# Row sums over four column tiles, stacked projections, and softmax sums from ScalarE

## The diff under test

`weigh` writes its products in turn to four (`rel`) or two (`pk`) stripes of output partitions, each stripe its own sum, and the projections `wout` and `wo` are stacked so that one product adds the stripes. `mix` writes a group of 16 tokens as four stripes of 32 partitions, with weights of 32 columns in place of 128. The column of ones is gone: ScalarE's exponentials add up their own rows, and VectorE adds the up to three partial sums in `heads_sum`. `wo` fills one bank in place of two. A region of PSUM is set to zero at the start, and two fills with ones are gone. The diff, cut to its core:

```diff
-        band = [sb(f"band{i}", [P, GROUP, P]) for i in range(2)]
+        band = [sb(f"band{i}", [P, GROUP + 1, 4 * H2]) for i in range(2)]
...
-                    seen = None
+                    seen, ways = None, 4 if kind == "rel" else 2
+                    wide = P // ways
...
-                        w = DH1 + 1 if kind == "rel" else DH2 + 1
-                        last = pe.matmul(bank[0:w, 0:P], val, probsT[:, j * P:(j + 1) * P],
-                                         start=(m == 0), stop=(m + 1 == len(tiles)))
+                        o = m % ways * wide
+                        last = pe.matmul(bank[o:o + (DH1 if kind == "rel" else DH2), 0:P], val, probsT[:, j * P:(j + 1) * P],
+                                         start=(m < ways), stop=(m + ways >= len(tiles)))
...
-                    for k in range(GROUP):
-                        own_at = (P - H2) * (k + 1)
-                        last = pe.matmul(bank[:, 0:P], wide[:, own_at:own_at + P], rows[n % RING][:, k, :],
-                                         start=(k == 0), stop=(k + 1 == GROUP))
+                    width = 4 * H2
+                    for k in range(4):
+                        for i in range(GROUP // 4):
+                            s = 4 * i + k
+                            own_at = width * (s + 1) - H2 * (k + 1)
+                            last = pe.matmul(bank[width * i:width * (i + 1), 0:P], wide[:, own_at:own_at + width],
+                                             rows[n % RING][:, s, :], start=(k == 0), stop=(k == 3))
...
-                    for half in range(2):
-                        bank = turned_bank(("wo", t, half))
-                        for h in range(H2 // 2):
-                            last = pe.matmul(bank[:, h * (D + 1):(h + 1) * (D + 1)], raw2[:, half * 4 + h, :],
-                                             wo[:, half * 4 + h, :], start=True, stop=True)
-                        last.then_inc(turned, 1)
+                    bank = turned_bank(("wo", t))
+                    n = DH2 if t % NT == 0 else P
+                    for h in range(H2):
+                        last = pe.matmul(bank[:, h * D:(h + 1) * D], raw2[0:n, h, :], wo[0:n, h, :], start=True, stop=True)
+                    last.then_inc(turned, 1)
...
+                        total = sum1[:, u[2], g:g + 1] if u[0] == "rel" else sum2[:, u[2], g:g + 1]
                         act.activation(probs[i][:, g * BANK:g * BANK + w], S_ps[:, bank * BANK:bank * BANK + w], ACT.Exp,
-                                       bias=rowmax[:, i:i + 1]).then_inc(freed["act"], 1)
+                                       bias=rowmax[:, i:i + 1], accum_out=total).then_inc(freed["act"], 1)
...
-                        for half in range(2):
-                            copy_bank(step + (half,), pko[:, 4 * half:4 * half + 4, :].rearrange("p h d -> p (h d)"), n=4 * (D + 1))
+                        copy_bank(step, pko[:].rearrange("p h d -> p (h d)"))
...
+            dve.memset(ps[:, 4 * BANK:7 * BANK], 0.0)
+            dve.drain()
...
+                    dve.tensor_reduce(inv[:], sums, AX.X, ALU.add)
+                    dve.drain()
+                    dve.reciprocal(inv[:], inv[:])
+                    dve.drain()
```

More of the change, by code:

```diff
@@ L212, in __init__ @@
                 turned(("pkT", step[1]))
-            elif kind == "wo":
-                for half in range(2):
-                    turned(step + (half,))
-            elif kind in ("q", "wout", "xT", "index", "turnv", "mix", "mixT"):
+            elif kind in ("q", "wo", "wout", "xT", "index", "turnv", "mix", "mixT"):
                 turned(step)
@@ L249, in program @@
         h0 = [sb(f"h0{i}", [P, D]) for i in range(2)]
-        v1 = sb("v1", [P, NT, H1, DH1 + 1])
+        v1 = sb("v1", [P, NT, H1, DH1])
         kT = sb("kT", [P, H2 // 2, S + P])
         vT = sb("vT", [P, H2 // 2, P])
-        v2 = sb("v2", [P, NT, H2 // 2, 2, DH2 + 1])
+        v2 = sb("v2", [P, NT, H2 // 2, 2, DH2])
         union = sb("union", [P, 16384])
@@ L267, in program @@
         qfeat = union[:, 14336:15872]
-        wq2 = sb("wq2", [D, P]); wk2 = sb("wk2", [D, P]); wv = sb("wv", [D, D]); wout = sb("wout", [DH1 + 1, H1, D + 1])
+        wq2 = sb("wq2", [D, P]); wk2 = sb("wk2", [D, P]); wv = sb("wv", [D, D]); wout = sb("wout", [P, H1, D])
         wpos = sb("wpos", [D, 2, H1, D])
@@ L272, in program @@
         bv = sb("bv", [P, D]); bout = sb("bout", [P, D]); gamma = sb("gamma", [P, D]); beta = sb("beta", [P, D])
-        wqf = sb("wqf", [D, H2 * DH2]); wpk = sb("wpk", [D, 2 * H2 * DKEY]); wo = sb("wo", [DH2 + 1, H2, D + 1])
+        wqf = sb("wqf", [D, H2 * DH2]); wpk = sb("wpk", [D, 2 * H2 * DKEY]); wo = sb("wo", [P, H2, D])
         keys = sb("keys", [P, 4, 4 * NKEY])
@@ L283, in program @@
         h0s = kT[:, 0, 768:1536].rearrange("p (t d) -> p t d", t=NT)
-        vst = sim[:].rearrange("p l k -> p (l k)")[:, 0:NT * H1 * (DH1 + 1)].rearrange("p (t h d) -> p t h d", t=NT, h=H1)
+        vst = sim[:].rearrange("p l k -> p (l k)")[:, 0:NT * H1 * DH1].rearrange("p (t h d) -> p t h d", t=NT, h=H1)
         kst = kT[D:P, 2, 0:S]
@@ L294, in program @@
         rowmax = sb("rowmax", [P, 2]); rowpart = sb("rowpart", [P, 2, 3])
-        raw1 = sb("raw1", [DH1 + 1, H1, P]); inv1 = sb("inv1", [P, H1])
-        raw2 = sb("raw2", [DH2 + 1, H2, P]); inv2 = sb("inv2", [P, H2])
+        raw1 = sb("raw1", [P, H1, P]); inv1 = sb("inv1", [P, H1]); sum1 = sb("sum1", [P, H1, 3])
+        raw2 = sb("raw2", [P, H2, P]); inv2 = sb("inv2", [P, H2]); sum2 = sb("sum2", [P, H2, 3])
         x2T = sb("x2T", [D, P])
-        relo = sb("relo", [P, H1, D + 1]); pko = sb("pko", [P, H2, D + 1]); tl_o = sb("tl_o", [P, D])
+        relo = sb("relo", [P, H1, D]); pko = sb("pko", [P, H2, D]); tl_o = sb("tl_o", [P, D])
         wtok = pko[:].rearrange("p h d -> p (h d)")[:, 0:PATCH // 2 * D].rearrange("p (a d) -> p a d", d=D)
@@ L340, in program @@
         k_dram = nc.dram_tensor("k_scratch", (D, B * S), F32, kind="Internal").ap()
-        v_dram = nc.dram_tensor("v_scratch", (B * S, H1 * (DH1 + 1)), F32, kind="Internal").ap()
+        v_dram = nc.dram_tensor("v_scratch", (B * S, H1 * DH1), F32, kind="Internal").ap()
         scratch = nc.dram_tensor("wtok_scratch", (PATCH, C, D), F32, kind="Internal").ap()
@@ L629, in project @@
                     for h in range(H1):
-                        last = pe.matmul(bank[:, h * (D + 1):(h + 1) * (D + 1)], raw1[:, h, :], wout[:, h, :],
-                                         start=True, stop=True)
+                        last = pe.matmul(bank[:, h * D:(h + 1) * D], raw1[:, h, :], wout[:, h, :], start=True, stop=True)
                     last.then_inc(turned, 1)
@@ L763, in keep_output @@
                     kind, t, h = u
-                    w = DH1 + 1 if kind == "rel" else DH2 + 1
                     dst = raw1[:, h, :] if kind == "rel" else raw2[:, h, :]
-                    act.activation(dst, bank_of(("out", u))[0:w, 0:P], ACT.Copy).then_inc(turned_kept, 1)
+                    act.activation(dst, bank_of(("out", u))[:, 0:P], ACT.Copy).then_inc(turned_kept, 1)
                 def copy_bank(key, dst, rows=P, n=BANK, func=ACT.Copy, **kw):
@@ L799, in keep_values @@
                 def keep_values(t):
-                    act.activation(v2[:, t % NT, :, :, 0:DH2],
+                    act.activation(v2[:, t % NT],
                                    bank_of(("turnv", t)).rearrange("p (q e d) -> p q e d", q=H2 // 2, e=2),
@@ L816, in walk_act @@
                     elif kind == "wout":
-                        copy_bank(step, relo[:].rearrange("p h d -> p (h d)"), n=H1 * (D + 1))
+                        copy_bank(step, relo[:].rearrange("p h d -> p (h d)"), n=H1 * D)
                     elif kind == "xT":
@@ L889, in _ @@
             dve.sem_inc(rows_free, RING)
-            dve.memset(vst, 1.0)
             for i in range(2):
@@ L911, in _ @@
             dve.tensor_copy(iota_ps, iota[:])
-            dve.memset(v2[:, :, :, :, DH2:DH2 + 1], 1.0)
             dve.drain()
@@ L966, in greatest, with heads_sum @@
                     ins.then_inc(max_ready, 1)
-                def heads_sum(o, inv, n, dst):
-                    dve.reciprocal(inv[:], o[:, :, D])
+                def heads_sum(o, sums, inv, n, dst):
+                    dve.tensor_reduce(inv[:], sums, AX.X, ALU.add)
                     dve.drain()
-                    dve.tensor_tensor(o[:, :, 0:D], o[:, :, 0:D], inv[:].unsqueeze(2).broadcast_to([P, n, D]), ALU.mult)
+                    dve.reciprocal(inv[:], inv[:])
                     dve.drain()
-                    dve.tensor_reduce(dst, o[:, :, 0:D].rearrange("p h d -> p d h"), AX.X, ALU.add)
+                    dve.tensor_tensor(o[:], o[:], inv[:].unsqueeze(2).broadcast_to([P, n, D]), ALU.mult)
+                    dve.drain()
+                    dve.tensor_reduce(dst, o[:].rearrange("p h d -> p d h"), AX.X, ALU.add)
                     dve.drain()
@@ L978, in after_attention @@
```

(21 more changed lines are left out.)

## The computation

```
h = h + rel_attention(layernorm(h))            # softmax(score) @ v, @ Wout
x = layernorm(h)
kv_scores, ind = product_key_top16(x)          # 16 table rows per token and head, softmax weights
k = einsum('bnhk,bnhkd->bnhd', kv_scores, keys_table[ind])
v = einsum('bnhk,bnhkd->bnhd', kv_scores, values_table[ind])
attn = softmax(causal(q @ k.T))
h = h + (attn @ v).reshape(b, n, 512) @ Wo
```

## Baseline

| what | value |
|---|---|
| median of 3 runs | 8289.56 us (8286.84 to 8292.79) |
| profiled execution | 8288.14 us, span 8286.4 us |
| busy: TensorE | 5748.3 us (69%) |
| busy: VectorE | 4012.9 us (48%) |
| busy: ScalarE | 2264.8 us (27%) |
| busy: GpSimd | 5852.4 us (71%) |
| granted TensorE clock, mean | 0.827 |
| chain that ended last | GpSimd 70%, issue 23%, TensorE 4%, VectorE 2% |

### One profiled run, no edit

One profiled execution on the slowest core, in us unless ns is written; L12 is line 12 of the kernel. 1 busy time (PEld: TensorE's weight loads), 2 busy tenths in 40 slices (PEclk: granted clock), 3 DMA queues, 4 the chain that ended last, 5 costly groups with the idle time before them and its releaser, 6 DMA issues.

```text
span 8286.4 us, 119159 instructions
## 1 busy us (share of the span) xinstructions
PE 5748.3 (69%) x34664; PEld 4614.3 (56%) x34664; DVE 4012.9 (48%) x15661; ACT 2264.8 (27%) x6026; POOL 5852.4 (71%) x6165
## 2 busy tenths in 40 slices
PE   4656666777787666677878566767888656677757
PEld 1345555556665555556666555555666545566545
DVE  2364454454555444455555444555555454455522
ACT  0122222223332222233333222222333222222213
POOL 0047777777777777777777777777777777777774
PEclk8777778888888787888888778888889877888878
DMA  5112222222222222222222222222222222222221
GB/s 111 22 34 54 55 54 55 55 55 58 54 54 56 54 54 55 55 55 59 55 55 55 55 54 54 55 54 55 58 55 55 54 55 54 54 54 54 53 53 34
DMA packets 236241, 451.25 MB, mean 54 GB/s; under 512 B 127971, under 2 KB 131828, under 8 KB 235061
## 3 DMA queue, kind: packets, MB, share of 16 engines
q0 software_dynamic: 198176, 409.44, 19.5%
q1 hardware_dynamic: 37430, 34.05, 1.9%
HBM read 434.86 MB, written 8.23 MB: 53 GB/s over the span
## 4 chain that ended last, share of the span: by engine, by line
POOL 70%; issue 23%; PE 4%; DVE 2%; DMA 0%; POOLq 0%; SPq 0%; ACT 0%; DVEq 0%; ACTq 0%
POOL union L464 70%; PE ps L491 1%; PE ps L604 1%; PE ps L589 0%; DMA union<-in_x 0%; PE ps L567 0%; PE ps L513 0%; PE ps L509 0%; PE ps L578 0%; POOLq L460 0%; PE ps L475 0%; PE ps L504 0%; SPq L364 0%; DVE stat L857 0%; DVE stat L865 0%
## 5 line engine op out<-in xcount | busy, mean ns | idle before, releaser
L464 POOL DMA_INDIRECT union<-in_kv,index x6144 | 5838.6, 950 | 2034.7 <-issue 2034.7
L676 PE MATMUL ps<-union,band 128*128 128x128 f32 x12288 | 2011.3, 340 | 2053.9 <-DMA union<-in_kv,index 1867.7
L676 PEld LDWEIGHTS ps<-union,band 128*128 128x128 f32 x12288 | 1949.4, 253 | 2130.7 <-issue 2129.3
L604 PE MATMUL ps<-union,v 128*65 128x128 f32 (+1 forms) x9600 | 1170.8, 276 | 57.4 <-ACT vT L797 38.5
L604 PEld LDWEIGHTS ps<-union,v 128*65 128x65 f32 (+1 forms) x9600 | 995.4, 120 | 158.3 <-ACT vT L797 44.0
L760 ACT ACTIVATE union<-ps 128x512 f32<-128x512 f32 (+3 forms) x1344 | 678.2, 551 | 1323.6 <-PE ps L589 1318.2
L752 ACT ACTIVATE union<-ps,rowmax 128x512 f32<-128x512 f32 (+3 forms) x1344 | 780.6, 650 | 549.2 <-DVE rowmax L965 346.8
L787 ACT ACTIVATE union<-ps 128x128 f32<-128x128 f32 x384 | 106.4, 277 | 2837.0 <-PE ps L676 2837.0
L946 DVE COPY_PREDICATED ps<-upper,ps 128x128 f32<-128x128 int32 x192 | 56.4, 294 | 1666.9 <-PE ps L567 1666.9
L961 DVE TENSOR_REDUCE rowpart<-ps 128x1 f32<-128x512 f32 (+3 forms) x1216 | 734.2, 644 | 62.1 <-PE ps L578 22.5
L578 PE MATMUL ps<-kT,q2T 64*128 64x512 f32 (+3 forms) x1536 | 673.1, 562 | 124.4 <-DVE scratch_v L926 117.0
(11 more groups left out here) (143 smaller groups left out, 4722.8 us busy)
## 6 DMA issues: line engine op xcount, KB each, us to landing
union<-in_kv,index POOLq DMA_INDIRECT x6144
union<-in_x SPq DMA_DIRECT2D x4, 2048.0 KB, 13.2
union<-in_x SPq DMA_DIRECT2D x4, 1920.0 KB, 21.7
rot<-in_c_rot SPq DMA_DIRECT2D x48, 128.0 KB, 2.7
v_scratch<-sim POOLq DMA_DIRECT2D x4, 408.0 KB, 5.1
v<-v_scratch SPq DMA_DIRECT2D x4, 408.0 KB, 5.7
xt<-xT_scratch SPq DMA_DIRECT2D x48, 32.2 KB, 2.6
h_scratch<-kT POOLq DMA_DIRECT2D x4, 384.0 KB, 12.7
```

The lines of the kernel that those rows point to most:

```text
L464: pool.indirect_dma_start(rows[n % RING][:, s, :], None, a["kv"], bass.IndirectOffsetOnAxis(index[t % 2][:, token:token + 1], 0),).then_in ...
L604: last = pe.matmul(bank[0:w, 0:P], val, probsT[:, j * P:(j + 1) * P], start=(m == 0), stop=(m + 1 == len(tiles)))
L676: last = pe.matmul(bank[:, 0:P], wide[:, own_at:own_at + P], rows[n % RING][:, k, :], start=(k == 0), stop=(k + 1 == GROUP))
```

## A guess before measuring

The prediction took GpSimd's gathers to bound the kernel, with only opening and tail able to change. It summed 3.5 (last mix) + 9.6 (pk weigh) - 0.6 (give-back) + 8 (opening) = 20.5 us off 8289.6: 8269 us, between 8257 and 8285.

## On the chip

New time over old: 0.9973, so close to no change.

| what | before | after |
|---|---|---|
| median | 8289.19 us (8286.84 to 8293.03, 7 runs) | 8265.38 us (8263.71 to 8270.53, 7 runs) |
| ratio of the times | | 0.9973 (95% interval 0.9961 to 0.9984) |
| span of the profiled execution | 8286.4 us | 8263.7 us |
| first scores product of the opening | 355.66 us | 353.86 us |
| from there to the first gather's start | 141.33 us | 136.21 us |

The ratio says 0.27% faster; the medians differ by 23.8 us. A sequence has 1536 positions (1024 tokens and 512 of text, and not 1152 in all): four of them make the 6144 gathers, one for each position, and a row of 1536 has the 12 blocks of 128 that `weigh` multiplies.

What follows compares the result with a forecast made beforehand.

Steps and rivals of the forecast that it cites:

- The kernel is bound by GpSimd's gathers, and only the ends can change: Whole kernel: 6144 gathers of 950 ns set the pace; only the opening before 496.99 us and the 79.6 us tail can change.
- a faster TensorE moves nothing there: Gather stretch, 7709.8 us at 1.255 us a step: rows come free in time, so faster TensorE work gains nothing.
- Weigh in the tail, 1.2 us off each of eight pk heads, 9.6 us in all: Tail: two column tiles would halve each head's 2.71 us if fully overlapped; weight loads leave 1.2 us off, 9.6 in all.
- The last mix, 3.5 us off, as full weight loads set its 6.18 us: Tail, last group's 16 products at 386 ns: 32 columns of weights and four column tiles bring 2 to 3 us.
- Reduction and wide copy give back 0.6 us: The extra reduction in heads_sum and one wide copy of pko cost about 0.6 us.
- The opening, 7 us for the first four rel heads and 1 us for the next four: Before the first index: four ways may save 1.7 us a head; DVE's search limits the second four; 8 us counted.
- The strongest way to the other side: Tail: no column tile overlap, lower clock; eight heads' weigh, 21.7 us, takes half as long again; about 8300 us; slower given 0.03.

## Looking back

### Why the prediction was right, and where its steps missed

The main cause of the gain is the weighted sum of the values (`weigh`) over column tiles: with it alone put back into one column tile the kernel took 8292.0 us, where the changed kernel takes 8265.38 us and the kernel before 8289.19 us. The forecast was 20.5 us off, to 8269 us; the medians moved by 23.8 us.

- **The kernel is bound by GpSimd's gathers, and only the ends can change.** Right in the main: TensorE's busy time fell by 1312.7 us and the time by 23.8. But "a faster TensorE moves nothing there" failed: the stretch from the first gather to the last fell from 7709.81 to 7702.95 us. A gather that starts while VectorE runs a product or sum of two SBUF operands waits for it, by up to 1.0 us. In the changed kernel these waits are 7.1 us shorter. Most of that is one operation, the multiplication of the table attention's output: its median start moved from 0.95 to 0.24 us into a gather's 1.25 us slot, and its waits fell from 9.6 to 3.0 us in all. That it sets single waits was shown by delaying it by about 0.9 us: its waits rose to 8.5 us, though the stretch stayed at 7703.41 us, as other waits shrank. With the mix alone put back to 128 columns of weights the stretch was 7710.61 us and the time 8274.99 us, but there it was another operation, the addition into the features, that waited longer (24.0 us against 18.6). Which part of the change moved the multiplication stays open.
- **Weigh in the tail, 1.2 us off each of eight pk heads, 9.6 us in all.** Right: 2.71 became 1.46 us, a head went from 6.94 to 5.69 us, and from the second head's scores to the end of the last head's sum it took 45.99 us in place of 55.06, 9.1 us less. Two column tiles gave 1.86 times, and the four of a rel head 2.72 / 0.78 = 3.5 times. The Trainium skill, "TensorE: Matmul & The Clock Gate", section "Measured speedup vs the span model", gives 2.38 times for three column tiles of 32 columns of weights and 512 moving columns. No run here has three tiles or that shape; both figures above are for 128 moving columns.
- **The last mix, 3.5 us off, as full weight loads set its 6.18 us.** The size was near (4.21 us), the reason was wrong, and the gain was mostly paid back. At a granted clock of 1.00 the same 16 products of the kernel before took 3.81 us, 238 ns each: the 6.18 us were the slow clock's. It stood at 0.50 when the last mix began, in both kernels, after TensorE had waited for gathers. Before, the long mix ran through the slow clock and the output projection behind it had the full clock; after, the mix is over in 1.97 us and the projection and the scores behind it run slow: 11.48 us in place of 8.47 from the mix's end to the second head's scores. With 17 idle products that kept TensorE busy to within 1 us of the mix, the mix took 1.11 us, the projection 1.76 in place of 3.31, the way to the second head's scores 8.99 us, and the tail 66.72 in place of 70.68 us. With the mix alone put back the tail was 71.12 us: the shorter mix is worth 0.4 us there.
- **Reduction and wide copy give back 0.6 us.** Mis-sized: from the end of the last pk head's sum to the end of the kernel it took 8.4 us in place of 7.2, and 0.5 us more are lost behind the last mix. In the 1.2 us the copy and the reduction themselves are 0.46 us; why the last addition starts 0.35 us later, and why 0.4 us more pass behind it, stays open.
- **The opening, 7 us for the first four rel heads and 1 us for the next four.** Mis-sized: 5.12 us in place of 8. (The first gather came 6.92 us earlier, but 1.80 us of that lie ahead of the attention and vary from kernel to kernel.) The first four heads gave 2.50 us. Weigh went from 2.72 to 0.78 us, but a head only from 7.26 to 6.13 us, as the ring of scores (3.27 us), first transposes (0.45), three copies by ScalarE (1.57) and the next exponential (0.67) sets the pace once weigh is short; and the second head's scores took 4.28 us in place of 2.59 at the lower clock. That loss of 1.7 us is not the code's: with equal code and the full clock at that place the opening took 134.05 us, 7.3 us less than before. The next four heads went from 28.60 to 25.16 us, 3.44 us. The chain does run through VectorE's searches there (422.0 to 437.5 us), but they left more room than the 1 us that was forecast.
- **ScalarE's added accumulator reads**, for which the forecast had no term, cost little on the path: there are 1344 of 209 ns, but with the sums left out the tail was only 0.39 us shorter.
- **The strongest way to the other side, column tiles that don't overlap and a lower clock that makes the eight heads' weigh half as long again,** did not come. The tiles overlap, and the heads' weigh ran at 1.46 us with the clock at 1.00. The mean granted clock did fall, from 0.827 to 0.707, and cost 2.5 us behind the last mix.

That the total came so near is in part luck. In the profiled executions the two ends gave 6.5 us less than forecast (8.92 in place of 12.5 in the tail, 5.12 in place of 8 in the opening), and 8.66 us without a term in the forecast more than made up for it: 6.86 in the gather stretch and 1.80 ahead of the attention.

### What to carry to other kernels

Where another engine's queue sets the pace, price a faster engine only at the ends, and then look for the ring that takes over when its step is short: here 1.94 us less in a step gave 1.13 us a head. Ahead of a burst that follows a wait, ask which work will meet the slow clock: here 4.21 us off the first piece shortened the tail by 0.4 us, as the slow clock passed to the next pieces. And check whether gathers issued by GpSimd start while VectorE runs a product of two SBUF operands: the phase between them was worth 6.86 of the 22.7 us here.

### What was not expected of the hardware

- A gather that starts during a VectorE product with both operands in SBUF takes up to 2.0 us in place of 0.94, and one under way isn't held up; 28 to 40 us of long gathers stood in each of the profiled stretches of 7.7 ms.
- The clock follows the work ahead of a burst closely enough to be moved by a few products. With 14 idle products, whose last ended at 8194.4 us, the last mix at 8197.9 us met a clock of 0.50; with 17, whose last ended 0.94 us ahead of it, the mix met 1.00.
- Equal code met the clock at different points of the opening: the same eight records of scores took 4.28 us in the changed kernel and 2.59 us in the profile with 17 idle products, 2.2 us between the two openings.
- The gathers' plain pace isn't the same in all runs. In the profile with 17 idle products the stretch less its long gathers was 7714.55 - 31.4 us, 1.2507 us a gather, against (7702.95 - 32.6) / 6143 = 1.2486 in the changed kernel: 13 us over the stretch. In these runs the kernel before took 8299.75 us in place of 8289.19, so only ratios within a set of runs compare.
